# Time warp: comparisons as TensorE differences and ScalarE signs, and a shorter form of the looked-up codes

## The edit

Both comparisons leave VectorE. TensorE writes the difference of two stretches of rows to PSUM as two float32 matmuls (by the identity and by its negative), and ScalarE takes the sign with a tiny bias. This is done once for "up" and once for "stop" in each pair. The spreading scan now combines by maximum and minimum, writes bf16 codes into a buffer of their own, and comes two pairs behind the row instead of one. Two more bf16 matmuls form the difference of neighbouring codes along each row, and ScalarE copies it over `upper`. A backward step then compares 128 odd numbers with the code by "at most", multiplies by these differences and sums, instead of picking one of 256 numbers by "equal". Six more small tables are filled by GpSimd at the start.

```diff
             @block.tensor
             def _(pe):
-                pe.wait_ge(edge_made, 9)
-                for m in range(PAIRS):
-                    exits = ps[4 + m % 2][:, 0:2 * P]
-                    pe.wait_ge(up_done, m + 1)
+                def difference(out, plus, less, done):
+                    pe.matmul(out, ident[:, :], plus, start=True, stop=False)
+                    pe.matmul(out, minus, less, start=False, stop=True).then_inc(done, 1)
+                def changes(m):
+                    out = ps[2][:, 0:2 * P].rearrange("p (i j) -> p i j", i=2)
+                    rows = exit_code[:, m % 2, :].rearrange("p (i j) -> p i j", i=2)
+                    pe.wait_ge(scan_done, m + 1)
+                    if m > 0:
+                        pe.wait_ge(change_done, m)
+                    pe.matmul(out, ident_bf, rows, start=True, stop=False)
+                    pe.matmul(out[:, :, 1:P], minus_bf, rows[:, :, 0:P - 1], start=False, stop=True)\
+                      .then_inc(change_psum, 1)
+                for m in range(PAIRS + 2):
+                    if m < PAIRS:
+                        pe.wait_ge(row_done, 2 * m + 1)
...
+                        difference(ps[1][:, 0:2 * P], cost[:, 2 * m:2 * m + 2, 0:P], cost[:, 2 * m:2 * m + 2, 1:P + 1], up_psum)
+                        pe.wait_ge(row_done, 2 * m + 2)
...
+                        difference(ps[0][:, 0:2 * P], cost[:, 2 * m + 1:2 * m + 3, 0:P], upper[:, 2 * m:2 * m + 2, :], stop_psum)
+                        exits = ps[4 + m % 2][:, 0:2 * P]
+                        pe.wait_ge(up_done, m + 1)
...
+                        pe.matmul(exits, step_ident, code[:, m % 2, :], start=True, stop=False)
+                        pe.matmul(exits, ones_bf[:, :], steps_2j.rearrange("p i j -> p (i j)"), start=False, stop=True)\
+                          .then_inc(code_psum, 1)
...
                     if m > 1:
+                        changes(m - 2)
+            @block.scalar
+            def _(act):
+                for m in range(PAIRS + 2):
+                    if m < PAIRS:
+                        act.wait_ge(up_psum, m + 1)
...
+                        act.activation(code[:, m % 2, :], ps[1][:, 0:2 * P], ACT.Sign, bias=just_below).then_inc(up_done, 1)
+                        act.wait_ge(stop_psum, m + 1)
...
+                        act.activation(stopped[:, m % 2, :], ps[0][:, 0:2 * P], ACT.Sign, bias=just_above)\
+                           .then_inc(stop_done, 1)
+                    if m > 1:
+                        act.wait_ge(change_psum, m - 1)
+                        act.activation(upper_flat[:, (m - 2) * 2 * P:(m - 1) * 2 * P], ps[2][:, 0:2 * P], ACT.Copy)\
+                           .then_inc(change_done, 1)
             @block.vector
-                def stops(m):
-                    dve.wait_ge(row_done, 2 * m + 2)
-                    dve.tensor_tensor(upper[:, pair(m), :], upper[:, pair(m), :], cost[:, bass.ds(2 * m + 1, 2), 0:P],
-                                      ALU.is_le).then_inc(stop_done, 1)
-                def ups(m):
-                    if m > 1:
-                        dve.wait_ge(code_psum, m - 1)
-                    dve.tensor_tensor(code[:, m % 2, :].rearrange("p (i j) -> p i j", i=2),
-                                      cost[:, pair(m), 1:P + 1], cost[:, pair(m), 0:P], ALU.is_lt).then_inc(up_done, 1)
                 def spread(m):
-                    at = bass.ds(2 * m * P, 2 * P)
                     dve.wait_ge(stop_done, m + 1)
+                    if m > 1:
+                        dve.wait_ge(change_psum, m - 1)
                     dve.wait_ge(code_psum, m + 1)
-                    dve.tensor_tensor_scan(upper_flat[:, at], upper_flat[:, at], ps[4 + m % 2][:, 0:2 * P],
-                                           0.0, ALU.add, ALU.min).then_inc(scan_done, 1)
+                    dve.tensor_tensor_scan(exit_code[:, m % 2, :], stopped[:, m % 2, :], ps[4 + m % 2][:, 0:2 * P],
+                                           0.0, ALU.max, ALU.min).then_inc(scan_done, 1)
                 for m in range(PAIRS):
                     above(2 * m)
-                    if m:
-                        ups(m - 1)
                     along(2 * m)
-                    if m:
-                        stops(m - 1)
                     above(2 * m + 1)
-                    if m:
-                        spread(m - 1)
+                    if m > 1:
+                        spread(m - 2)
                     along(2 * m + 1)
...
                     dve.scalar_tensor_tensor(
-                        junk, steps_256.rearrange("p (j t) -> p j t", t=2), codes[:, i + 1:i + 2],
-                        upper[:, i, :].unsqueeze(2).to_broadcast([P, P, 2]),
-                        ALU.is_equal, ALU.mult, accum_out=codes[:, i:i + 1]).then_inc(followed, 1)
+                        junk, odd_steps, codes[:, i + 1:i + 2], upper[:, i, :],
+                        ALU.is_le, ALU.mult, accum_out=codes[:, i:i + 1]).then_inc(followed, 1)
```

More of the change, by code:

```diff
@@ L883, in decoder_layer @@
         code = carve(2, 2 * P, dt=BF16)
+        stopped = carve(2, 2 * P)
+        exit_code = carve(2, 2 * P, dt=BF16)
         steps_2j = carve(2, P, dt=BF16)
         step_ident = carve(P, dt=BF16)
+        ident_bf, minus_bf = carve(P, dt=BF16), carve(P, dt=BF16)
+        minus = carve(P)
+        just_above, just_below = carve(1), carve(1)
         steps_256 = carve(2 * P)
@@ L890, in decoder_layer @@
         passed = carve(2, P)
-        junk = carve(P, 2)
+        junk = carve(P)
         lowest = carve(P, rows=HALF)
@@ L899, in decoder_layer @@
         upper_flat = upper.rearrange("p i j -> p (i j)")
+        odd_steps = steps_256.rearrange("p (j t) -> p j t", t=2)[:, :, 0]
         PAIRS = HALF // 2
@@ L908, in decoder_layer @@
         stop_done, up_done, code_psum, scan_done = sem("stop_done"), sem("up_done"), sem("code_psum"), sem("scan_done")
+        stop_psum, up_psum, change_psum, change_done = (
+            sem("stop_psum"), sem("up_psum"), sem("change_psum"), sem("change_done"))
         far_psum, middle_step = sem("far_psum"), sem("middle_step")
@@ L943, in _ @@
                                    ALU.mult).then_inc(edge_made, 1)
-                pool.tensor_scalar(step_ident, ident[:, :], STEP, None, ALU.mult).then_inc(edge_made, 1)
+                pool.memset(steps_2j[HALF:HALF + 1, :, :], STEP / 2).then_inc(edge_made, 1)
+                pool.wait_ge(edge_made, 6)
+                pool.tensor_scalar(step_ident, ident[:, :], STEP / 2, None, ALU.mult).then_inc(edge_made, 1)
                 pool.tensor_scalar(steps_256, iota_256[:, :], STEP, None, ALU.mult).then_inc(edge_made, 1)
@@ L947, in _ @@
                 pool.memset(passed, 0.0).then_inc(edge_made, 1)
+                pool.tensor_scalar(ident_bf, ident[:, :], 1.0, None, ALU.mult).then_inc(edge_made, 1)
+                pool.tensor_scalar(minus_bf, ident[:, :], -1.0, None, ALU.mult).then_inc(edge_made, 1)
+                pool.tensor_scalar(minus, ident[:, :], -1.0, None, ALU.mult).then_inc(edge_made, 1)
+                pool.memset(just_above, 1e-35).then_inc(edge_made, 1)
+                pool.memset(just_below, -1e-35).then_inc(edge_made, 1)
@@ L960, in _ @@
-                pe.wait_ge(row_done, HALF)
-                pe.matmul(ps[0][0:HALF, 0:P], ident[:, HALF:P], cost[:, HALF, P:0:-1],
-                          start=True, stop=True).then_inc(far_psum, 1)
+                pe.wait_ge(edge_made, 15)
+                def difference(out, plus, less, done):
[10 more added lines that the diff above has]
+                      .then_inc(change_psum, 1)
@@ new lines, in _ @@
+                for m in range(PAIRS + 2):
+                    if m < PAIRS:
+                        pe.wait_ge(row_done, 2 * m + 1)
+                        if m > 0:
+                            pe.wait_ge(up_done, m)
+                        difference(ps[1][:, 0:2 * P], cost[:, 2 * m:2 * m + 2, 0:P], cost[:, 2 * m:2 * m + 2, 1:P + 1], up_psum)
+                        pe.wait_ge(row_done, 2 * m + 2)
+                        if m > 0:
+                            pe.wait_ge(stop_done, m)
+                        difference(ps[0][:, 0:2 * P], cost[:, 2 * m + 1:2 * m + 3, 0:P], upper[:, 2 * m:2 * m + 2, :], stop_psum)
+                        exits = ps[4 + m % 2][:, 0:2 * P]
+                        pe.wait_ge(up_done, m + 1)
+                        if m > 1:
+                            pe.wait_ge(scan_done, m - 1)
+                        pe.matmul(exits, step_ident, code[:, m % 2, :], start=True, stop=False)
+                        pe.matmul(exits, ones_bf[:, :], steps_2j.rearrange("p i j -> p (i j)"), start=False, stop=True)\
+                          .then_inc(code_psum, 1)
+                    if m == PAIRS:
+                        pe.wait_ge(row_done, HALF)
+                        pe.matmul(ps[3][0:HALF, 0:P], ident[:, HALF:P], cost[:, HALF, P:0:-1],
```

(71 more changed lines are left out.)

## The program it belongs to

```python
def _dtw_cost(D):                       # D: 128 x 128 distances of one sequence
    row0 = jnp.cumsum(D[0])
    def row_step(prev_row, d_row):
        first = d_row[0] + prev_row[0]
        def col_step(left, inp):
            d_ij, up, diag = inp
            r = d_ij + jnp.minimum(jnp.minimum(up, left), diag)
            return (r, r)
        ...
def _backtrack(R, T1, T2):
    def step(carry, _):
        ...
        choice = jnp.argmin(jnp.stack([cd, cu, cl]))     # diagonal, up, left
        ni = jnp.where(choice <= 1, i - 1, i)
        nj = jnp.where((choice == 0) | (choice == 2), j - 1, j)
        ...
def _align_one(small, large):
    R = _dtw_cost(_pairwise_euclidean(small, large))
    i_idx, j_idx, valid = _backtrack(R, T_small, T_large)
    contrib = small[i_idx] * valid[:, None]
    return jnp.zeros((T_large, d)).at[j_idx].add(contrib)
x = x + attn(layernorm(x))
x = x + vmap(_align_one)(ctx, layernorm(x))
x = x + ffn(layernorm(x))
```

## Where the time went without the edit

| what | value |
|---|---|
| time before, median of 3 | 1574.13 us (1571.03 to 1577.3) |
| the profiled execution | 1572.18 us, span 1570.4 us |
| VectorE (DVE) busy | 1205.3 us, 77% of the span |
| TensorE (PE) busy | 1163.9 us, 74% |
| ScalarE (ACT) busy | 686.8 us, 44% |
| warp phase, first and last of its instructions | about 538 to 664 us |
| first row of the warp (waits for its distances) | 545.74 us |
| 63 backward steps | 629.4 to 662.7 us |
| granted clock, 20 to 40 us, TensorE busy 20.00 of 20 us | 1.00 |
| L504, float32 matmul of 256 columns, x512 | 117.2 us busy, 0.229 us each |

### One profiled run, no edit

The page is one execution under the profiler, slowest core; times in us unless marked ns, Lnnn a source line. Parts: engine busy times, 40 slices in busy tenths (PEclk is TensorE's granted clock), DMA queues, the critical chain, the costliest instruction groups (busy, mean ns, idle before and its releaser), DMA issues. The chain is left out here.

```text
span 1570.4 us, 26205 instructions
## 1 busy us (share of the span) xinstructions
PE 1163.9 (74%) x6328; PEld 922.0 (59%) x6329; DVE 1205.3 (77%) x3185; ACT 686.8 (44%) x1776; POOL 707.0 (45%) x708
## 2 busy tenths in 40 slices
PE   5699999999999422046663599999999999997000
PEld 4588888888888300045552276776767767675000
DVE  4798898888976399857785388887888878885586
ACT  2386676676765300025541244444444444443233
POOL 4555554654653000006777234334333343344696
PEclk9799999999998755566665799999999999999555
DMA  3304224134043239067754221212212112110695
GB/s 91 104 5 148 67 79 147 53 94 147 22 149 99 66 98 382 4 210 235 268 182 131 69 64 59 65 61 67 67 57 67 61 64 69 57 61 25 252 358 199
DMA packets 130369, 176.79 MB, mean 113 GB/s; under 512 B 11660, under 2 KB 109712, under 8 KB 128016
## 3 DMA queue, kind: packets, MB, share of 16 engines
q1 hardware_dynamic: 117648, 142.53, 28.5%
q0 software_dynamic: 12672, 33.71, 5.7%
HBM read 114.05 MB, written 63.19 MB: 113 GB/s over the span
## 5 line engine op out<-in xcount | busy, mean ns | idle before, releaser
L1595 PE MATMUL bank<-arena 128*128 x1088 | 240.7, 379 | 0.6 <-ACT arena L1626 0.5
L1573 PE MATMUL bank<-arena 128*128 x544 | 240.2, 594 | 0.1
L1528 POOL DMA_INDIRECT pair_out_scratch<-arena x136 | 142.9, 1051 | 198.6 <-ACT arena L1633 164.5
L1595 PEld LDWEIGHTS bank<-arena 128*128 128x128 f32 x1088 | 204.1, 190 | 27.4 <-issue 1.1
L1670 DVE TENSOR_TENSOR arena<-bank,arena 128x512 f32<-128x512 f32 x136 | 94.0, 691 | 121.5 <-PE bank L1573 121.5
L1573 PEld LDWEIGHTS bank<-arena 128*128 128x128 f32 x544 | 103.6, 191 | 116.8 <-issue 115.1
L1226 POOL DMA_INDIRECT slots_scratch<-arena x128 | 123.9, 968 | 79.9 <-issue 73.5
L1626 ACT ACTIVATE arena<-bank 128x512 f32<-128x512 f32 x136 | 70.2, 602 | 169.7 <-PE bank L1585 169.7
L1643 ACT ACTIVATE arena<-arena 128x512 f32<-128x512 f32 x136 | 85.8, 631 | 131.7 <-DVE arena L1691 128.5
L504 PE MATMUL bank<-arena 128*128 128x256 f32 x512 | 117.2, 388 | 5.0 <-DVE arena L392 5.0
L504 PEld LDWEIGHTS bank<-arena 128*128 128x128 f32 x512 | 99.1, 195 | 19.0 <-issue 5.3
(11 more groups left out here) (266 smaller groups left out, 2751.2 us busy)
## 6 DMA issues: line engine op xcount, KB each, us to landing
arena<-slots_scratch SPq DMA_DIRECT2D x136, 129.0 KB, 2.2
arena<-x_dram SPq DMA_DIRECT2D x34, 512.0 KB, 4.5
arena<-ctx_rows_dram SPq DMA_DIRECT2D x32, 512.0 KB, 6.3
arena<-pair_out_scratch SPq DMA_DIRECT2D x32, 512.0 KB, 7.3
x_scratch<-arena SPq DMA_DIRECT2D x14, 1024.0 KB, 7.1
arena<-x_scratch SPq DMA_DIRECT2D x28, 512.0 KB, 8.3
arena<-ctx_cols_dram SPq DMA_DIRECT2D x16, 512.0 KB, 9.2
arena<-w_dram SPq DMA_DIRECT2D x16, 512.0 KB, 10.4
```

Of the source, the lines that this page charges most:

```text
L1528: pool.indirect_dma_start(out=pair_out[:, :], out_offset=bass.IndirectOffsetOnAxis(ap=dest_now[j][:, u:u + 1], axis=0), in_=y[j][:, u, :], ...
L1573: ins = pe.matmul(ps[u][:, :], xs_t[:, u, c, :], pick(w1_sb, e[u])[:, :, c, :].rearrange("p e n -> p (e n)"), start=(c == 0), stop=(c == K ...
L1595: ins = pe.matmul(ps[4 + u][:, 0:D], h_t[:, u, c, :], pick(w2_sb, e[u])[:, :, c, :].rearrange("p e n -> p (e n)"), start=(c == 0), stop=(c ...
```

## Measured

Run time went down by 1.1%.

The changed kernel takes 1556.55 us (median of 4 runs, 1553.56 to 1557.47), the kernel before 1573.27 us beside it: a ratio of 0.9888, with a 95% interval of 0.9863 to 0.9912, or 16.7 us less. The profiled execution took 1553.56 us with a span of 1551.8 us, 18.6 less than that of the profiled execution before.

A forecast was written before the change was run, and what follows sets the result against it. VectorE alone was taken to set the time in the row loop, with TensorE keeping up mostly after the change. From 1574 us, 9 us off for the loop and 9 for the backward steps gave 1556 us, range 1548 to 1566.

The forecast's parts named there:

- TensorE's price: Row loop: a float32 product of 256 columns costs 0.229 us at full clock, so TensorE needs 1.5 us a pair.
- an allowance for the low clock: Row loop: put at 2.15 us a pair, VectorE needing about 2.07, as TensorE keeps up only most of the time.
- a comparison in a wait costs half its length: Row loop: two comparisons leaving VectorE save 0.36 us a pair, 11 us over 31 pairs, as they filled waits.
- the backward steps: Serial chain of 63 steps, 256 elements shrinking to 128: 0.139 us less each, 8.8 us in all.
- nothing at the end of the loop: End of the row loop: no gain or loss either way.
- The way to the other side: TensorE at low clock sets 3.0 us a pair; loop loses 18 us, backward chain returns 8.8: about 1583 us; slower: 0.05.

## Review

### Why the prediction held, and which of its terms did not

**The main cause.** The kernel is 16.7 us faster (1573.27 to 1556.55) for two separate reasons that add up: the loop over the rows went from 78.28 to 68.43 us, because the two comparisons of each pair left VectorE, and the 63 serial backward steps from 33.33 to 24.93 us, because each handles 128 elements instead of 256. The stretch between the two grew by 2.2 us. With the wide steps put back alone, the kernel took 1566.19 us: the rows still 68.4 us, the steps 33.3. Of the 9.85 us that the rows lost, 0.9 only moved: the spreading scan now comes two pairs behind, so the second pair has none (1.6 us instead of 2.5) and one more runs behind the last row.

**The step that failed: TensorE's price.** The prediction took 0.229 us for a float32 product of 256 columns at full clock from a group of 512 instructions (line L504 of the kernel before), and so 1.5 us of TensorE a pair against 2.07 us of VectorE: TensorE would keep up, but for a little time at the low clock. In the trace each such product is two instructions of 0.216 us from start to start, 0.43 us in all, and a pair costs 1.73 us for its four and 0.44 us for its four bf16 products, 2.17 us at full clock. TensorE, not VectorE, now sets the loop: it was busy in all of 40 us (553 to 593 us), its products starting without a gap. With one float32 product added to each pair and the output unchanged, a pair took 2.60 us and the kernel 1571.27 us, no faster than before the change (ratio 0.9993). With one product left out (the codes are then not those of the real path), most pairs took 2.03 us and the kernel 1550.5 us.

The sign of it was there to see: 64 sequences times two projections of two products each are 256 products in the code of L504, where the profile counts 512 instructions. The count of a group divided by that of the code is the number of instructions in one operation.

The Trainium skill, "FP8 and Floating Point Precision" (TensorE Precision Notes), says that a true float32 product goes four times through the array. The trace agrees: 0.43 us against 0.108 us for the bf16 product of as many columns in the same pair.

**Why the number came out right all the same.** The prediction put the loop at 2.15 us a pair, 0.08 above its figure for VectorE, as an allowance for the low clock. The measured 2.17 us has another reason. The low clock cost little in the changed kernel: TensorE had no pause from 544.5 us on and was granted 1.00 from about 548 us, and VectorE's first spreading scan waited 0.73 us. The estimate of the loop owed its hit to an allowance of the right size for the wrong thing, and that is luck. In the total, too, two misses partly cancel: 18 us were forecast to go and 16.7 went, but the kernel before measured 1573.27 us beside it, 0.9 under the 1574 that the forecast started from.

**Right: a comparison in a wait costs half its length.** The prediction valued the two comparisons at 0.36 us a pair together, where their busy time was 0.42 and 0.40, because they had run in waits of the chain from row to row. VectorE's own pair without them is 2.03 us (predicted 2.07; before, most pairs took 2.44). With the up comparison alone put back, an instruction of 0.42 us, most pairs took 2.24 us, 0.21 more.

**Right: the backward steps.** Predicted 8.8 us, measured 8.40: a step starts 0.396 us after the one before it instead of 0.53. No load hid the gain: in the changed kernel the loads had ended by 630 us, the steps at 644.6.

**Wrong by 2.2 us: nothing at the end of the loop.** Before, the last codes took one short bf16 product pair behind VectorE's last comparison. After, TensorE is behind when the last row ends and still has the float32 products of the last pair to do; the middle step of VectorE queues for them. VectorE's timeline of the changed kernel from the last row on:

```profile
612.36 0.28 DVE L1087 TENSOR_TENSOR arena<-arena 64x128 f32<-64x128 f32 x1
...
613.27 0.69 DVE L1064 TENSOR_TENSOR_SCAN arena<-arena,bank 128x256 bf16<-128x256 f32 x1 [0.62 <-ACT arena L1025]
...
615.63 0.28 DVE L1090 TENSOR_TENSOR arena<-bank,arena 64x128 f32<-64x128 f32 x1 [1.68 <-PE bank L1002]
```

The two comparisons of the last pair are gone from this stretch (0.5 us), and one more spreading scan lies in it (0.6); what is left of the difference, to within 0.2 us, are the two waits, 0.62 and 1.68 us. With one product less in each pair the first wait was gone, the second was 0.66 us, and the stretch took 6.25 us instead of 7.65.

**The way to the other side did not come.** It was feared that TensorE would stay at the low clock and set 3.0 us a pair. It was busy without a pause from 544.5 us on and granted 1.00 from its second pair on. But the 3.0 us were too low: at the low clock two of the float32 products took 1.7 us.

```profile
545.55 1.06 PE L970 MATMUL bank<-arena 128*128 128x256 f32 x2
...
547.25 0.82 PE L970 MATMUL bank<-arena 128*128 128x256 f32 x2
```

Four of them at that pace are 3.4 us, and four bf16 ones come on top, 0.21 us each at the low clock (559.36 to 560.00 us with the up comparison back on VectorE): by estimate above 4 us a pair.

### What to carry to other kernels

Before work is moved to an idle engine, multiply out what one operation costs there, in instructions as the profile counts them: here four float32 products a pair filled an engine that had been a quarter busy at half its clock, and a fifth left nothing of the gain (1571.27 us, a ratio of 0.9993). Work that sits in the waits of a serial chain is worth only what it adds beyond the wait (0.21 of 0.42 us here), while what is taken from an instruction that is the chain itself counts in full (63 times 0.13 us here). A pipeline that runs at its slowest engine's pace is paid for once more at its end, when the others wait for it to drain (waits of 0.62 and 1.68 us here).

### What the runs showed of the hardware that was not expected

- The granted clock of a stretch does not follow its busy share alone. With the up comparison on VectorE, TensorE was busy 35.29 of 50 us in the rows (71%) at a clock of 1.00; in the kernel before, a stretch of the next phase (720 to 760 us) had it busy 26.23 of 40 us (66%) at a mean of 0.68, and one of an earlier phase (500 to 510 us) 9.66 of 10 us at 0.83. What tells them apart was not tried.
- ScalarE's sign with a bias from a tile took 476 ns, its copy of as many elements from PSUM 385 ns. The Trainium skill, "ScalarE: Activation LUTs" (What ACT_TABLE_LOAD costs), gives about 93 ns for each such operand of one value per partition; the 91 ns here agree, though the two instructions also differ in their function, and no run here separates the two.
- The 64 signs and 32 copies of the loop took turns on ScalarE with no load of a function table between them: the profile counts 40 table loads before and 40 after.
